# Attention head loop of a two-layer kernel: fewer loads per head, shifts sent from ScalarE, reordered matmuls

## The diff under test

The scratch for queries and keys gets the order head, part, channel, position, so that a head's high and low parts lie together. A head is loaded with four transfers instead of six: `k_st` (both parts) and `q_hh` (the high part read twice) in 128 partitions each, counted on their own semaphore, and `q_lx` and `k_hx`, counted on another one that only the turned scores wait for. The four shift transfers move from SyncE's to ScalarE's queue. `move_out` sends two transfers instead of four. The scores' two matmuls of a tile alternate with the turned scores' halves. In the last head the sums of head 6 move into the middle of the loop, and the normalisation chain is partly put behind `output`, `norm_apply` after the last one. `norm_stats` goes between two steps of `output`. The first four value items run k tile by k tile. The last wait of an image asks for four projected tiles, not one.

```
 def layer0(nc, x, w_qkv, w_proj, gn_scale, gn_bias, b_qk, b_v, b_proj, x1_dram):
-    q_dram = [nc.dram_tensor(f"q_{p}_scratch", (C, N), F32, kind="Internal").ap() for p in ("hi", "lo")]
-    k_dram = [nc.dram_tensor(f"k_{p}_scratch", (C, N), F32, kind="Internal").ap() for p in ("hi", "lo")]
...
+    q_dram = nc.dram_tensor("q_scratch", (HEADS, 2, HD, N), F32, kind="Internal").ap()
+    k_dram = nc.dram_tensor("k_scratch", (HEADS, 2, HD, N), F32, kind="Internal").ap()
...
-                def load_head(head, loads):
-                    e, rows = head % 2, slice(head * HD, (head + 1) * HD)
-                    lo, hi = slice(0, HD), slice(HD, P)
-                    for n in loads:
-                        dst, src = ((q_hh[lo, e, :], q_dram[0]), (q_hh[hi, e, :], q_dram[0]),
-                                    (k_st[lo, e, :], k_dram[0]), (k_st[hi, e, :], k_dram[1]),
-                                    (q_lx[lo, e, :], q_dram[1]), (k_hx[lo, e, :], k_dram[0]))[n]
-                        sp.dma_start(dst.bitcast(F32), src[rows, :]).then_inc(qk_loaded[e], 16)
+                def load_head(head):
+                    e = head % 2
+                    sp.dma_start(k_st[:, e, :].bitcast(F32), k_dram[head].rearrange("p d n -> (p d) n")).then_inc(qk_loaded[e], 16)
+                    sp.dma_start(q_hh[:, e, :].bitcast(F32),
+                                 q_dram[head, 0:1].broadcast_to([2, HD, N])).then_inc(qk_loaded[e], 16)
+                    sp.dma_start(q_lx[0:HD, e, :].bitcast(F32), q_dram[head, 1]).then_inc(lx_loaded[e], 16)
+                    sp.dma_start(k_hx[0:HD, e, :].bitcast(F32), k_dram[head, 0]).then_inc(lx_loaded[e], 16)
...
                 def load_v(head):
...
-                def spread_shift(b, head):
-                    sp.wait_ge(shift_ready, b * HEADS + head + 1)
-                    row = q_lx[HD:HD + 1, head % 2, :].bitcast(F32).rearrange("p (t q i) -> p t q i", q=4, i=32)
-                    for quad in range(4):
-                        sp.dma_start(row[:, :, quad, :], shift_t[quad * 32:quad * 32 + QT, :]).then_inc(shift_in[head % 2], 16)
...
                 def move_out(b, head):
...
-                    for part in range(2):
-                        for c in range(2):
-                            dst = ho[part][e * HD:(e + 1) * HD, pair, c * BANK:(c + 1) * BANK]
-                            sp.dma_start(dst.bitcast(F32), o_stage[c * HD:(c + 1) * HD, part, :].bitcast(F32)).then_inc(o_moved, 16)
+                    for c in range(2):
+                        sp.dma_start(ho_parts[e * HD:(e + 1) * HD, :, pair, c * BANK:(c + 1) * BANK].bitcast(F32),
+                                     o_stage[c * HD:(c + 1) * HD, :, :].bitcast(F32)).then_inc(o_moved, 16)
...
                 with sp.Fori(0, B) as b:
...
-                            sp.dma_start(dst[part][pair * P:(pair + 1) * P, half * BANK:(half + 1) * BANK],
+                            sp.dma_start(dst[2 * pair:2 * pair + 2, part, :, half * BANK:(half + 1) * BANK],
...
-                            load_head(0, range(4))
+                            load_head(0)
...
-                            load_head(0, range(4, 6))
...
-                            load_head(1, range(3))
-                        if i == 9:
-                            load_head(1, range(3, 6))
-                        if i == QK_ITEMS - 2:
-                            spread_shift(b, 0)
+                            load_head(1)
...
-                        if h < HEADS - 1:
-                            spread_shift(b, h + 1)
...
-                            load_head(h + 2, range(6))
+                            load_head(h + 2)
...
+                def spread_shift(b, head):
+                    act.wait_ge(shift_ready, b * HEADS + head + 1)
+                    row = q_lx[HD:HD + 1, head % 2, :].bitcast(F32).rearrange("p (t q i) -> p t q i", q=4, i=32)
+                    for quad in range(4):
+                        act.dma_start(row[:, :, quad, :], shift_t[quad * 32:quad * 32 + QT, :]).then_inc(shift_in[head % 2], 16)
...
                 def output_hi(b, h):
...
                 with act.Fori(0, B) as b:
...
+                        if i == QK_ITEMS - 1:
+                            spread_shift(b, 0)
...
+                        if h < HEADS - 1:
+                            spread_shift(b, h + 1)
...
                 def shifts(b, h):
...
-                    nc.vector.tensor_tensor(shift[:, 0:QT], half_max[:, :, 0], half_max[:, :, 1], ALU.min).then_inc(shift_done, 1)
+                    nc.vector.tensor_reduce(shift[:, 0:QT], half_max[:], AX_X, ALU.min).then_inc(shift_done, 1)
...
-                def output(b, h):
+                def output(b, h, between=None):
...
+                    if between is not None:
+                        norm_stats(b + 1, *between)
...
-                            for part in range(5):
+                            for part in range(2):
...
-                            for k in range(KC):
-                                norm_apply(b_next, k)
-                        if h >= 1:
+                        if 2 <= h < 2 + KC:
+                            output(b, h - 1, (h - 2, 0))
+                            norm_stats(b_next, h - 2, 1)
+                        elif h >= 1:
...
-                        if 2 <= h < 2 + KC:
-                            for half in range(HALVES):
-                                norm_stats(b_next, h - 2, half)
+                    for part in range(2, 5):
+                        norm_chain(b_next, part)
...
+                    for k in range(KC):
+                        norm_apply(b_next, k)
...
-                def scores(b, h, t):
+                def scores(b, h, t, half):
...
-                    if t == 0:
-                        pe.wait_ge(qk_loaded[e], b * 4 * 96 + (h // 2 + 1) * 96)
+                    if t == 0 and half == 0:
+                        pe.wait_ge(qk_loaded[e], b * 4 * 32 + (h // 2 + 1) * 32)
...
-                    for half in range(HALVES):
-                        if not (h == 0 and t == 0):
-                            pe.wait_ge(max_done, b * HEADS * 2 * QT + (h * QT + t) * 2 + half - 1)
-                        nc.tensor.matmul(ps[:, half, :], q_hh[:, e, t * P:(t + 1) * P], k_st[:, e, half * BANK:(half + 1) * BANK],
-                                         start=True, stop=True).then_inc(s_ready, 1)
...
-                def scores_turned(b, h, t):
+                    if not (h == 0 and t == 0):
+                        pe.wait_ge(max_done, b * HEADS * 2 * QT + (h * QT + t) * 2 + half - 1)
+                    nc.tensor.matmul(ps[:, half, :], q_hh[:, e, t * P:(t + 1) * P], k_st[:, e, half * BANK:(half + 1) * BANK],
+                                     start=True, stop=True).then_inc(s_ready, 1)
...
+                def scores_turned(b, h, t, half):
...
-                    if t == 0:
+                    if t == 0 and half == 0:
+                        pe.wait_ge(lx_loaded[e], b * 4 * 32 + (h // 2 + 1) * 32)
...
-                    if h == 0 and t < 2:
-                        pe.wait_ge(qk_lo_done, b * QK_ITEMS + (14, 16)[t])
-                    else:
-                        pe.wait_ge(exp_done, b * HEADS * KT + h * KT + t - 1)
-                    for half in range(HALVES):
-                        cols = slice(half * BANK, (half + 1) * BANK)
-                        out = ps[:, ST_BANK + 2 * (t % 2) + half, :]
-                        nc.tensor.matmul(out, k_st[:, e, t * P:(t + 1) * P], q_hh[:, e, cols], start=True, stop=False)
-                        last = nc.tensor.matmul(out, k_hx[0:HD + 1, e, t * P:(t + 1) * P], q_lx[0:HD + 1, e, cols],
-                                                start=False, stop=True)
-                    last.then_inc(st_ready, 1)
+                    if half == 0:
+                        if h == 0 and t < 2:
+                            pe.wait_ge(qk_lo_done, b * QK_ITEMS + (14, 16)[t])
+                        else:
+                            pe.wait_ge(exp_done, b * HEADS * KT + h * KT + t - 1)
+                    cols = slice(half * BANK, (half + 1) * BANK)
+                    out = ps[:, ST_BANK + 2 * (t % 2) + half, :]
+                    nc.tensor.matmul(out, k_st[:, e, t * P:(t + 1) * P], q_hh[:, e, cols], start=True, stop=False)
+                    last = nc.tensor.matmul(out, k_hx[0:HD + 1, e, t * P:(t + 1) * P], q_lx[0:HD + 1, e, cols],
+                                            start=False, stop=True)
+                    if half == 1:
+                        last.then_inc(st_ready, 1)
...
                 def sums_across(b, h):
...
+                def items(i, k_tiles):
...
+                    for k in k_tiles:
+                        for n, (h, w) in enumerate(THREE):
+                            last = nc.tensor.matmul(ps[:, i % 4, :], ho[h][:, k, i * P:(i + 1) * P], wq[w][:, k, 2 * C:3 * C],
```

(63 more changed lines are left out.)

## The computation

```
h = group_norm(x, gn_scale, gn_bias); hf = h.reshape(B, C, N)
qkv = einsum('oc,bcn->bon', qkv_w, hf) + qkv_b[None, :, None]
q, k, v = split(qkv, 3, axis=1)           # each to (B, 8, 64, N)
attn = softmax(einsum('bhcn,bhcm->bhnm', q * scale, k), axis=-1)
out = einsum('bhnm,bhcm->bhcn', attn, v).reshape(B, C, N)
x = x + (einsum('oc,bcn->bon', proj_w, out) + proj_b[None, :, None])
```

## The kernel as it stood

| | |
|---|---|
| median of three runs | 3435.88 us (3432.59 to 3437.67) |
| profiled execution: time, span | 3433.08 us, 3431.3 us |
| busy share of the span | PE 84%, DVE 56%, POOL 31%, ACT 28% |
| granted TensorE clock, share of full speed | 0.906 mean; 0.86 in 850 to 1006 us (heads of one image), 1.00 in 2790 to 3430 us (layer 1) |
| L579 (scores) idle before it for the loads of queries and keys | 361.4 us |
| L594 (turned scores) mean of one matmul | 449 ns |
| L623 (projection) idle before it for the reciprocal L467 | 75.2 us |

### One profiled run, no edit

One profiled execution on the slowest core, in us unless ns is written; L12 is line 12 of the kernel. 1 busy time (PEld: TensorE's weight loads), 2 busy tenths in 40 slices (PEclk: granted clock), 3 DMA queues, 4 the chain that ended last, 5 costly groups with the idle time before them and its releaser, 6 DMA issues. The chain is left out here.

```text
span 3431.3 us, 37334 instructions
## 1 busy us (share of the span) xinstructions
PE 2881.1 (84%) x11776; PEld 1998.5 (58%) x11776; DVE 1935.0 (56%) x2574; ACT 946.1 (28%) x1163; POOL 1068.5 (31%) x453
## 2 busy tenths in 40 slices
PE   6778977898778778877887788778878699999999
PEld 5544754474447445744564456446544488888887
DVE  5467356745663567356645663665366655555555
ACT  2233122213321332122223312331233233333333
POOL 0355045505540553055315521552156100000000
PEclk9888988998889888988998899889888899999999
DMA  5442643263336432633253435333633422222222
GB/s 175 135 83 53 175 115 83 71 178 88 82 84 178 100 83 77 184 77 83 81 178 77 83 90 178 73 78 105 175 82 63 133 83 83 83 83 81 79 75 74
DMA packets 276255, 354.92 MB, mean 103 GB/s; under 512 B 157712, under 2 KB 158352, under 8 KB 276112
## 3 DMA queue, kind: packets, MB, share of 16 engines
q1 hardware_dynamic: 276112, 353.02, 38.7%
HBM read 195.37 MB, written 117.44 MB: 91 GB/s over the span
## 5 line engine op out<-in xcount | busy, mean ns | idle before, releaser
L455 DVE TENSOR_REDUCE half_max<-ps 128x1 f32<-128x512 f32 x1024 | 659.6, 686 | 611.2 <-PE ps L579 596.9
L283 POOL TENSOR_TENSOR acc<-acc,pt 128x1024 f32<-128x1024 f32 x384 | 910.8, 2372 | 30.1
L316 ACT ACTIVATE pt<-ps 128x1024 f32<-128x1024 f32 x512 | 522.9, 1026 | 877.1 <-PE ps L595 877.1
L579 PE MATMUL ps<-k_st,q_hh 128*128 128x512 f32 x1024 | 432.4, 488 | 372.7 <-DMA k_hx<-k_hi_scratch 361.4
L283 POOL TENSOR_TENSOR acc<-pt 128x1024 f32<-128x1024 f32 x64 | 152.9, 2389 | 1558.1 <-ACT pt L316 1558.1
L579 PEld LDWEIGHTS ps<-k_st,q_hh 128*128 128x128 f32 x1024 | 224.3, 226 | 550.0 <-DMA k_hx<-k_hi_scratch 282.9
L594 PE MATMUL ps<-q_hh,k_st 128*128 128x512 f32 x1024 | 459.9, 449 | 30.2 <-DMA q_lx<-shift_t 25.9
L595 PE MATMUL ps<-q_lx,k_hx 65*128 65x512 f32 x1024 | 450.9, 440 | 0.0
L614 PE MATMUL ps<-pt,v_sb 128*64 128x512 f32 x2048 | 450.7, 592 | 0.0
L614 PEld LDWEIGHTS ps<-pt,v_sb 128*64 128x64 f32 x2048 | 146.4, 137 | 290.7 <-issue 272.5
L594 PEld LDWEIGHTS ps<-q_hh,k_st 128*128 128x128 f32 x1024 | 227.4, 222 | 97.6 <-issue 35.7
(11 more groups left out here) (110 smaller groups left out, 3723.5 us busy)
## 6 DMA issues: line engine op xcount, KB each, us to landing
q_hh<-q_hi_scratch SPq DMA_DIRECT2D x128, 256.0 KB, 3.8
xb<-x SPq DMA_DIRECT2D x36, 512.0 KB, 5.1
x_res<-x_scratch SPq DMA_DIRECT2D x66, 256.0 KB, 3.1
v_scratch<-pt SPq DMA_DIRECT2D x64, 256.0 KB, 2.6
q_hi_scratch<-pt SPq DMA_DIRECT2D x64, 256.0 KB, 2.1
q_lo_scratch<-pt SPq DMA_DIRECT2D x64, 256.0 KB, 2.4
k_hi_scratch<-pt SPq DMA_DIRECT2D x64, 256.0 KB, 2.5
k_lo_scratch<-pt SPq DMA_DIRECT2D x64, 256.0 KB, 2.9
```

What stands on the lines that cost most here:

```text
L283: nc.gpsimd.tensor_tensor(sums, pt[:, 0, :] if j == 1 else sums, pt[:, j, :], ALU.add).then_inc(acc_done, 1)
L316: nc.scalar.activation(pt[:, t, :], ps[:, bank:bank + 2, :].rearrange("p a n -> p (a n)"), ACT.Exp).then_inc(exp_done, 1)
L455: nc.vector.tensor_reduce(half_max[:, t, half:half + 1], ps[:, half, :], AX_X, ALU.max, negate=True).then_inc(max_done, 1)
L579: nc.tensor.matmul(ps[:, half, :], q_hh[:, e, t * P:(t + 1) * P], k_st[:, e, half * BANK:(half + 1) * BANK], start=True, stop=True).then_i ...
```

## Forecast, written ahead of the run

TensorE was taken to pace the head loop, standing still at head boundaries for late loads. Gains of about 360, 100, 60 and 20 us, up to 540, less 80, gave 2975 us, between 2890 and 3100.

## Measured

Change in run time: +30.7%.

The kernel became 31% slower: 4492.47 us against 3436.78 us in paired runs, ratio 1.3074 with a 95% interval of 1.3051 to 1.3097. The forecast was 2975 us. The profiled execution took 4495.58 us.

What follows compares the result with a forecast made beforehand.

Steps and rivals of the forecast that it cites:

- the pace of the old loads: Head boundary: at 1.5 MB in 9.5 us, 1 MB lands near 915 to 916.6, just when the values end.
- the wait at the head boundary: Next head's scores wait 6.53 us for loads; removing most of 44.7 us an image gives about 360 us, plus 100 low clock.
- The way to slower that it named: Shift rows queue behind 1.5 MB of loads, boundaries keep their wait, ScalarE loses 2.8 us; about 3470 us, slower 0.03.
- 540 us of gains: Whole kernel: about 360 us boundary waits, some 100 low clock, 60 last-head sums, perhaps 20 spread maxima matmuls.
- taken off 80: Deduction of 80 us: VectorE keeps head cycles from falling below about 20.5 us, and shifts may land after the values end.
- the forecast had 20.5: Head loop: a cycle of 29 us falls to about 20.5 us, not lower.
- The wait of the projection for the reciprocal, the reordered last head: Last head: moving its sums removes most of 9.4 us an image, 60 us in all.
- The reason given for 20.5 us: Head loop: VectorE needs 11.0 us a head for maxima, close to 19 to 20 us with shift, reciprocal and output steps.
- the spread maxima matmuls: Maxima matmuls: spreading them gives perhaps 20 us.

## Afterwards

### Why the prediction was wrong

**Main cause.** The change writes two kinds of transfer so that their DRAM side begins with a dimension of 2, and such a transfer moves on two of the sixteen DMA engines. The stores of queries and keys to the scratch then run at 51 GB/s with a DMA share of 0.13, where the stage before ran at 203 GB/s, and hold the two staging buffers, so that the query and key stage of an image grew from 59.6 to 198 us (some 18 us of that are the load's). The load of `q_hh`, read twice by a leading 2, took 16.6 us to land. With the stores split by head the changed kernel took 3591 us, with `q_hh` split into two loads 3834 us, with both 2928 us. So the stores cost 3834 - 2928 = 906 us and the load 3591 - 2928 = 663 us; the sum, 1569 us, is within 5 us of the 1565 us that lie between 2928 and the 4492 us measured. One padding row after each head in the kernel before, which makes its stores begin with a 2 and changes nothing else of note, cost 897 us (4326 against 3429). That it is two engines is read from the share, 0.13 for 2/16 = 0.125, and from the packet records (two at once for 90% of a stretch of stores, each 2 KB packet as quick as before, 84 ns); while the scores wait for `q_hh` it is two for 84% of the time. The records do not name the engines.

**The step that failed.** The prediction took the pace of the old loads, 1.5 MB in 9.5 us, for the new ones, and so had 1 MB landed at the end of the value matmuls, with the wait at the head boundary mostly gone. A pace measured for transfers of 64 rows was carried over to one with another first dimension. The 0.5 MB of the new `q_hh` had landed only 16.6 us after their issue, and the scores waited 9.2 us at a boundary instead of the 6.5 us before. This step cost the 663 us.

**What the prediction left out.** The changed stores had no term in its sum at all. The new scratch order was read as the means for fewer loads; that the two heads of a tile no longer lie in one run of 128 rows, and what this does to the store, was not priced. It is the larger of the two costs, 906 us, in a stage that the prediction did not look at.

**The way to slower that it named** was loads and shift rows held up on the DMA engines. Late transfers it was, but not by that mechanism: the shift rows hardly wait (49.9 us in the whole span, 25.9 us before), `q_hh` itself is late, and the price was 3470 us where 4492 us was measured.

**What held.** Taken together, the rest of the change does what was forecast. With the two transfers split the kernel took 2928 us, 501 us less than before, where the forecast had added up 540 us of gains and taken off 80, 460. Head cycles, taken from the issues of `k_st` over five cycles (1133.85 to 1276.96 us before, 944.59 to 1043.55 us with both split), fell from 28.6 us to 19.8 us (the forecast had 20.5), the wait for loads from 361.4 to 24.7 us, the mean matmul of the scores from 488 to 420 ns with the granted clock at 0.974 instead of 0.906. The wait of the projection for the reciprocal, 75.2 us, is gone. The reason given for 20.5 us was wrong all the same, and the agreement is luck: the prediction held that VectorE, with 19 to 20 us of work a head, would not let a cycle fall further. Over five cycles of the kernel with both transfers split VectorE is busy 79.8 of 99.0 us, 16.0 us a cycle, and TensorE 96.3 us, 19.3 of 19.8: TensorE sets the pace. VectorE had 17.4 us a cycle before; the shift's minimum takes 0.17 us as a reduction where it took 1.82 us as an elementwise minimum. Taken one by one, the spread maxima matmuls and the reordered last head were not measured.

### What to carry to other kernels

Price a rewritten transfer by its first dimension on both sides, not by its bytes. Here 0.5 MB of `k_st` with 128 rows first landed in 3.9 us once `q_hh` was split, and 0.5 MB of `q_hh` with a 2 first in 16.6 us. So put rows or channels first, and copies and pairs of heads inside or in transfers of their own. Saving an issue of 0.6 us by joining two loads cost here about 11 us a head cycle (30.7 against 19.3 with that load alone split). When the layout of a scratch changes, look at every transfer that touches it, writers too, and check that rows which were one contiguous run still are. In this profile such transfers showed as waits on DMA with a DMA share near 2/16.

### What the runs showed of the hardware

A slow transfer delayed others issued behind it in the same queue. The median time to land of `k_hx`, 64 rows and 256 KB, was 6.3 us before, and 17.5 us after, issued behind `q_hh`; `v_sb` went from 6.5 to 14.0 us. With `q_hh` alone split they were 5.9 and 4.6 us, with the stores alone split still 17.0 and 14.0 us, so it is `q_hh` that delays them. The kernel after:

```profile
q_lx<-q_scratch SPq DMA_DIRECT2D x64, 256.0 KB, 5.6
k_hx<-k_scratch SPq DMA_DIRECT2D x64, 256.0 KB, 17.5
v_sb<-v_scratch SPq DMA_DIRECT2D x64, 256.0 KB, 14.0
```

`q_lx`, issued right behind `q_hh`, shows 5.6 us. It counts on the same semaphore as `k_hx`, so this may only be the moment when sixteen counts of both together had come; the runs don't settle it.

The clock fell with the waits: it stood at 0.66 of full speed over the query and key stage after the change, with TensorE busy 80 of 198 us, and at 0.92 before, busy 50 of 60 us. Of the 198 us a part is therefore matmuls at the lower of the two levels (0.63 us instead of 0.40), which no run here separates from the wait itself.
